# Another order of the units in the loop of a transformer block: first MLP layer behind five projection units, second attention inside the first output projection

## The edit

In the loop TensorE's order becomes: values of tile 0 and scores of tile 0, the three other value units, scores of tile 1, the transposes of the second norm, five query/key units, the four units of the first MLP layer, attention of tile 0, the second MLP layer, half of the first output projection, attention of tile 1, the other half, the sixth query/key unit, the second output projection, and the last two query/key units. The list of banks follows this order. `h1` is split into its parts tile by tile, with a semaphore for each tile, and ScalarE's and VectorE's lists are put in the new order: the four splits of the GELU come behind the statistics, the rows and the transpose of the first norm. In the first step the sixth query/key unit stands before the second output projection, and the load, the normalising and the turning of the rows for step 2 are earlier.

```diff
@@ -29,8 +29,8 @@
 
 
 
-UNITS = ["v0", "ln2t", "v1", "v2", "v3", "ff1_0", "ff1_1", "ff1_2", "ff1_3", "qk0", "qk1", "qk2", "qk3", "qk4",
-         "ff2_0", "ff2_1", "o0", "o1", "qk5", "qk6", "qk7"]
+UNITS = ["v0", "v1", "v2", "v3", "ln2t", "qk0", "qk1", "qk2", "qk3", "qk4", "ff1_0", "ff1_1", "ff1_2", "ff1_3",
+         "ff2_0", "ff2_1", "o0", "qk5", "o1", "qk6", "qk7"]
 BANK = {unit: i % 3 for i, unit in enumerate(UNITS)}
 BANK["ln1t"] = 1
 
@@ -198,10 +198,10 @@
 
         exp_made, v_made, pt_made, att_hi_made = sems("exp_made", 4), sems("v_made", 4), sem("pt_made"), sems("att_hi_made", 4)
         qk_made, gelu_made = sems("qk_made", 8), sems("gelu_made", 4)
-        h1_hi_made, h2_hi_made = sem("h1_hi_made"), sem("h2_hi_made")
+        h1_hi_made, h2_hi_made = sems("h1_hi_made", 2), sem("h2_hi_made")
 
         max_made, sub_made, sum_made, inv_made = sems("max_made", 2), sems("sub_made", 4), sems("sum_made", 2), sems("inv_made", 2)
-        scaled1, scaled2, h1_lo_made, h2_lo_made = sem("scaled1"), sem("scaled2"), sem("h1_lo_made"), sem("h2_lo_made")
+        scaled1, scaled2, h1_lo_made, h2_lo_made = sem("scaled1"), sem("scaled2"), sems("h1_lo_made", 2), sem("h2_lo_made")
         stats1_made, stats2_made = sems("stats1_made", 2), sems("stats2_made", 2)
         mv1_made, mv2_made, xn1_made, xn2_made = sem("mv1_made"), sems("mv2_made", 2), sems("xn1_made", 2), sems("xn2_made", 2)
         g_hi_made, g_lo_made, att_lo_made = sems("g_hi_made", 4), sems("g_lo_made", 4), sems("att_lo_made", 4)
@@ -327,9 +327,9 @@
             sp.wait_ge(stored, 16)
             load_res(0, Turn(1, 0))
             load_gate(gate2, 1, 0, gate2_in)
+            load_x(2, Turn(3, 2))
             for i in range(6, SMALL):
                 load_small(i)
-            load_x(2, Turn(3, 2))
             sort_features(1, 64)
             load_x(3, Turn(4, 3))
 
@@ -402,9 +402,7 @@
                 t, n = divmod(u, 2)
                 bank = BANK[f"v{u}"]
                 hold(pe, *drained[bank])
-                if u == 0:
-                    pe.wait_ge(h1_hi_made, this.made)
-                    pe.wait_ge(h1_lo_made, this.made)
+                pe.wait_ge(h1_lo_made[t], this.made)
                 tok, cols = slice(t * P, (t + 1) * P), slice(2 * INNER + n * HALF, 2 * INNER + (n + 1) * HALF)
                 three_products(dense[bank][:, :, :].rearrange("p a b -> p (a b)"),
                                [(h1_hi[:, c, tok], h1_lo[:, c, tok], wqkv_hi[:, c, cols], wqkv_lo[:, c, cols])
@@ -445,8 +443,8 @@
                 bank = BANK[f"qk{u}"]
                 hold(pe, *drained[bank])
                 if u == 0:
-                    pe.wait_ge(h1_hi_made, nxt.made)
-                    pe.wait_ge(h1_lo_made, nxt.made)
+                    for t in range(TILES):
+                        pe.wait_ge(h1_lo_made[t], nxt.made)
                 for j in range(2):
                     cols = slice((2 * u + j) * P, (2 * u + j + 1) * P)
                     three_products(dense[bank][:, j, :],
@@ -514,9 +512,10 @@
                 pe.wait_ge(w_hi_made, parts)
                 pe.wait_ge(w_lo_made, parts)
 
-            def left_by_step(this):
-
-                for u in range(5, 8):
+            def left_by_step(prev, this):
+
+                drained[BANK["o1"]] = (o_biased[1], prev.made)
+                for u in range(6, 8):
                     drained[BANK[f"qk{u}"]] = (qk_made[u], this.made)
 
             def first_step():
@@ -546,37 +545,40 @@
                 split(OUT_PARTS)
                 project_out(0, this)
                 attend(1, this)
+                project_qk(5, nxt)
                 project_out(1, this)
-                for u in range(5, 8):
+                for u in range(6, 8):
                     project_qk(u, nxt)
 
             def step(s):
                 prev, this, nxt = turns(pe, s)
                 sent = pe.snap(s * 64)
-                left_by_step(this)
+                left_by_step(prev, this)
                 values(0, this)
                 scores(0, this)
-                rows2_transposed(prev)
                 values(1, this)
-                scores(1, this)
                 values(2, this)
                 values(3, this)
+                scores(1, this)
+                rows2_transposed(prev)
+                for u in range(5):
+                    project_qk(u, nxt)
                 for u in range(4):
                     ff1(u, prev)
-                for u in range(5):
-                    project_qk(u, nxt)
                 attend(0, this, sent)
                 ff2(0, prev)
                 ff2(1, prev)
-                project_out(0, this)
+                project_out(0, this, pairs=range(0, HP))
                 attend(1, this, sent)
+                project_out(0, this, pairs=range(HP, PAIRS))
+                project_qk(5, nxt)
                 project_out(1, this)
-                for u in range(5, 8):
+                for u in range(6, 8):
                     project_qk(u, nxt)
 
             def last_step():
                 prev, this, _ = turns(pe, STEPS - 1)
-                left_by_step(this)
+                left_by_step(prev, this)
                 values(0, this)
                 scores(0, this)
                 rows2_transposed(prev)
@@ -662,6 +664,9 @@
                 act.wait_ge(whole_made, count)
                 nc.scalar.activation(dst[:, :, cols], src[:, :, cols], ACT.Copy).then_inc(made, 1)
 
+            def h1_high(t, turn):
+                high_part(h1_hi, h1, h1_made, h1_hi_made[t], turn.made, slice(t * P, (t + 1) * P))
+
             def flat(ps):
                 return ps[:, :, :].rearrange("p a b -> p (a b)")
 
@@ -729,7 +734,8 @@
                 take_pt(0, 0, this)
                 exp(1, 0, this)
                 take_pt(0, 1, this)
-                high_part(h1_hi, h1, h1_made, h1_hi_made, nxt.made)
+                for t in range(TILES):
+                    h1_high(t, nxt)
                 exp(1, 1, this)
                 split_high(V_PARTS + 6)
                 att_high(0, 0, this)
@@ -753,14 +759,24 @@
 
             def step(s):
                 prev, this, nxt = turns(act, s)
-                scores_and_values(this, prev)
+                take_v(0, this)
+                exp(0, 0, this)
+                take_v(1, this)
+                h1_high(0, nxt)
+                exp(0, 1, this)
+                take_v(2, this)
+                act.wait_ge(v_done[3], this.made)
+                h1_high(1, nxt)
                 take_v(3, this)
+                take_qk(0, nxt)
+                exp(1, 0, this)
+                take_qk(1, nxt)
                 exp(1, 1, this)
-                high_part(h1_hi, h1, h1_made, h1_hi_made, nxt.made)
+                high_part(h2_hi, h2, h2_made, h2_hi_made, prev.made)
+                for u in range(2, 5):
+                    take_qk(u, nxt)
                 for u in range(4):
                     gelus(u, prev)
-                for u in range(5):
-                    take_qk(u, nxt)
                 for t in range(TILES):
                     for b in range(2):
                         att_high(t, b, this)
@@ -800,7 +816,8 @@
 
             for i in range(Q_PARTS):
                 split_high(i)
-            high_part(h1_hi, h1, h1_made, h1_hi_made, 1)
+            for t in range(TILES):
+                h1_high(t, first)
             split_high(Q_PARTS)
 
             take_qk(0, first)
@@ -905,8 +922,8 @@
                 dve.wait_ge(hi_made, count)
                 nc.vector.tensor_tensor(lo[:, :, cols], src[:, :, cols], hi[:, :, cols].bitcast(F32), ALU.subtract).then_inc(made, 1)
 
-            def h1_low(nxt):
-                low_part(h1_lo, h1, h1_hi, h1_hi_made, h1_lo_made, nxt.made)
+            def h1_low(t, nxt):
+                low_part(h1_lo, h1, h1_hi, h1_hi_made[t], h1_lo_made[t], nxt.made, slice(t * P, (t + 1) * P))
 
             def h2_low(prev):
                 low_part(h2_lo, h2, h2_hi, h2_hi_made, h2_lo_made, prev.made)
@@ -993,29 +1010,30 @@
                 maxima(1, 1, this)
                 subtract(1, 1, this)
                 split_low(V_PARTS + 5)
-                h1_low(nxt)
+                for t in range(TILES):
+                    h1_low(t, nxt)
                 sums(1, 0, this)
                 sums(1, 1, this)
                 split_low(V_PARTS + 6)
                 att_low(0, 0, this)
                 split_low(V_PARTS + 7)
                 att_low(0, 1, this)
-                for i in range(8, 10):
-                    split_low(V_PARTS + i)
+                split_low(V_PARTS + 8)
+                far = far_turn(dve, 0)
+                ln1_stats(far, 48)
+                split_low(V_PARTS + 9)
+                ln1_rows(far)
+                turn_rows1(far)
                 split_low(V_PARTS + 10)
                 project_biased(0, this)
                 split_low(V_PARTS + 11)
                 att_low(1, 0, this)
                 att_low(1, 1, this)
-                far = far_turn(dve, 0)
```

(31 more changed lines are left out.)

## The program it belongs to

```python
mod = silu(c) @ W_mod + b_mod                      # 64 x 1536
sh_msa, sc_msa, g_msa, sh_mlp, sc_mlp, g_mlp = split(mod, 6)
x = x + g_msa * attention(layernorm(x) * (1 + sc_msa) + sh_msa)
x = x + g_mlp * (gelu((layernorm(x) * (1 + sc_mlp) + sh_mlp) @ W1 + b1) @ W2 + b2)

# attention: 16 heads of 64
q, k, v = split(h @ W_qkv, 3)                      # 256 -> 3 x 1024
attn = softmax(q k^T / 8)                          # 64 x 64 per head and sequence
out = (attn v) @ W_out + b_out                     # 1024 -> 256
```

## The kernel as it stood

| | before |
|---|---|
| time, median of 3 runs | 749.94 us |
| the profiled execution's own time | 748.24 us |
| its span in the profile | 746.4 us |
| TensorE matmuls busy | 679.0 us (91%) |
| TensorE weight loads busy | 633.5 us (85%) |
| VectorE busy | 466.3 us (62%) |
| ScalarE busy | 308.2 us (41%) |
| GpSimd busy | 235.3 us (32%) |
| mean granted TensorE clock | 0.977 of full speed |
| 16 DMA engines, mean | 90 GB/s |

### One profiled run, no edit

One profiled execution on the slowest core, in us unless ns is written; L12 is line 12 of the kernel. 1 busy time (PEld: TensorE's weight loads), 2 busy tenths in 40 slices (PEclk: granted clock), 3 DMA queues, 4 the chain that ended last, 5 costly groups with the idle time before them and its releaser, 6 DMA issues.

```text
span 746.4 us, 20485 instructions
## 1 busy us (share of the span) xinstructions
PE 679.0 (91%) x8462; PEld 633.5 (85%) x8462; DVE 466.3 (62%) x876; ACT 308.2 (41%) x537; POOL 235.3 (32%) x327
## 2 busy tenths in 40 slices
PE   6977789989899898989989898998989989898997
PEld 5876688988889798888988888898988979888897
DVE  5563755839466583856749376583946758385564
ACT  3562424426162451626336163442616245162442
POOL 2023232242333324233332424234233332323232
PEclk9999899999999999999999999999999999999999
DMA  8530242341404324050431414233140432415101
GB/s 280 159 102 18 68 127 75 104 107 56 126 28 132 79 88 117 34 152 31 126 84 68 114 35 137 67 118 93 56 126 28 129 82 84 115 40 152 32 2 43
DMA packets 98850, 67.46 MB, mean 90 GB/s; under 512 B 55056, under 2 KB 93392, under 8 KB 98832
## 3 DMA queue, kind: packets, MB, share of 16 engines
q1 hardware_dynamic: 98832, 67.21, 31.1%
HBM read 44.25 MB, written 22.94 MB: 90 GB/s over the span
## 4 chain that ended last, share of the span: by engine, by line
PE 50%; DVE 22%; DMA 12%; ACT 6%; issue 5%; SPq 3%; POOL 1%; DVEq 0%; POOLq 0%
PE dense L376 42%; DMA probs_t<-turned_rows 6%; DMA turned_rows<-xn 5%; PE att L376 5%; DVE probs L839 4%; DVE row_max L834 4%; DVE h_lo L906 4%; DVE xn L935 3%; DVE att_lo L943 3%; PE scores L376 2%; SPq L294 2%; ACT h_hi L663 2%; DVE g_hi L920 1%; ACT probs L672 1%; DVE h L876 1%
## 5 line engine op out<-in xcount | busy, mean ns | idle before, releaser
L376 PE MATMUL dense<-h_hi,wqkv_hi 128*128 128x256 f32 x512 | 148.7, 290 | 0.8 <-DVE h_lo L906 0.8
L376 PE MATMUL dense<-h_lo,wqkv_hi 128*128 128x256 f32 x512 | 145.5, 284 | 0.0
L376 PE MATMUL dense<-h_hi,wqkv_lo 128*128 128x256 f32 x512 | 145.3, 284 | 0.0
L659 ACT ACTIVATE qk<-dense 128x512 f32<-128x512 f32 x128 | 74.9, 598 | 164.0 <-PE dense L376 164.0
L1182 POOL TENSOR_TENSOR probs<-probs,row_inv 128x512 f32<-128x512 f32 x64 | 69.1, 1083 | 176.0 <-DVE row_inv L847 176.0
L376 PE MATMUL dense<-wout_hi,att_hi 128*128 128x256 f32 x256 | 79.4, 310 | 32.8 <-DVE att_lo L943 32.0
L376 PEld LDWEIGHTS dense<-h_hi,wqkv_hi 128*128 128x128 f32 x512 | 98.8, 193 | 5.6 <-ACT gelu L691 2.1
L376 PEld LDWEIGHTS dense<-h_lo,wqkv_hi 128*128 128x128 f32 x512 | 98.9, 193 | 0.0
L376 PEld LDWEIGHTS dense<-h_hi,wqkv_lo 128*128 128x128 f32 x512 | 98.8, 193 | 0.0
L659 ACT ACTIVATE att_hi<-att 128x512 fp32r<-128x512 f32 x64 | 34.8, 595 | 142.7 <-PE att L376 142.7
L376 PEld LDWEIGHTS dense<-wout_hi,att_hi 128*128 128x128 f32 x256 | 54.8, 214 | 34.7 <-issue 34.6
(11 more groups left out here) (105 smaller groups left out, 1562.7 us busy)
## 6 DMA issues: line engine op xcount, KB each, us to landing
probs_t<-turned_rows SPq DMA_DIRECT2D x112, 128.0 KB, 2.8
gate<-gate_rows SPq DMA_DIRECT2D x64, 128.0 KB, 3.1
turned_rows<-xn SPq DMA_DIRECT2D x14, 512.0 KB, 2.7
turned_rows<-probs SPq DMA_DIRECT2D x14, 512.0 KB, 2.7
x_ln<-in_x_dram SPq DMA_DIRECT2D x18, 256.0 KB, 2.9
x_res<-in_x_dram SPq DMA_DIRECT2D x16, 256.0 KB, 2.7
features<-x_ln SPq DMA_DIRECT2D x60, 64.0 KB, 2.2
h<-features SPq DMA_DIRECT2D x60, 64.0 KB, 2.5
```

The lines of the kernel that those rows point to most:

```text
L376: return nc.tensor.matmul(ps, a, b, start=start, stop=stop)
L659: nc.scalar.activation(dst, src, ACT.Copy).then_inc(made, 1)
```

## Measured

The kernel now needs 7.9% less time.

The changed kernel takes 691.89 us (4 runs, 690.98 to 692.61), the kernel before 750.93 us in the same comparison (4 runs, 748.8 to 752.75). The ratio is 0.9214, interval 0.9185 to 0.9243: 59.0 us less, where 46 were forecast.

A forecast was written before the change was run, and what follows sets the result against it. TensorE was taken to set the loop's time: 2.0 + 0.6 + 0.5 - 0.4 = 2.7 us a step, times 14 = 38 us, plus 8 us at the start, so 750 - 46 = 704 us, range 692 to 722.

The forecast's parts named there:

- its larger half: Loop, before the second output projection: the 2.1 us copy and split disappear behind other TensorE work, 2.0 us a step.
- The clock's share: Loop, behind the second attention's idle stretch: most of the low granted clock goes, by estimate 0.6 us a step on average.
- the 44.9 us that the prediction gave every step: Loop: TensorE sets the time of 14 steps of about 44.9 us each, scores to scores.
- The rest of the loop's reordering: Loop: first probabilities turned about 2 us earlier, +0.5 us a step; GELU splits behind the rows' transpose, -0.4 us.
- The wait for the transfer of the turned probabilities: Loop: no GELU splits ahead of turning the first probabilities, so the 0.5 us wait a step goes.
- The 0.4 us of new waiting in the second MLP layer: Loop: all four GELU splits now stand behind the rows' transpose, costing 0.4 us a step where the second layer starts.
- The danger named as the strongest: Loop: first layer waiting for h2's low part, second for four splits; 3.5 us late each step gives 753 us; slower 0.03.
- 8 us for the first steps: Start: next rows normalised and sent earlier, most of a 7.2 us wait and a 2 us wait go, 8 us.
- TensorE's wait for the attention's result in the first step: First step: its own 2 us wait goes too, counted within the 8 us.
- the wait of 7.2 us ahead of the scores of step 1: Start: a single TensorE wait behind the 8.9 us wait for h; most of it goes, within the 8 us.
- The last step hardly changes: Last step: hardly any change expected, with no term for it in the sum.

## Afterwards

### Why the prediction was right in direction and too small

The forecast was 704 us, 692 to 722; the kernel takes 691.89 us, just under the range.

**The main cause: TensorE no longer stands idle behind the second attention, and no longer comes out of that idle stretch at half clock.** Before, it waited 2.1 us in each step for the attention's result to be copied and split. With the second attention put inside the first output projection and one query/key unit put ahead of the second, and of the rest of the change only what that order needs (banks, VectorE's drain of the first projection), the kernel before took 706.5 us against 752.0 us, 45.5 of the 59.0 us; with that part alone taken out of the changed kernel it took 744.4 us against 691.9 us. The mechanism was forecast rightly, and so was its larger half: 2.0 us a step was said, and with this part alone periods at full clock fell from 43.4 to 41.3 us, 2.1 us.

**The clock's share was put too low; this is the largest step that failed.** The prediction took 0.6 us a step on average for the half clock behind that wait. In the profiled execution it was 0.92 us: 8 of 13 periods of the kernel before are 1.5 us longer than the others, with the same waits and a mean clock of 0.96 in place of 1.00. The 0.6 us were an estimate for which no count of the steps was given, and it does not fit the 44.9 us that the prediction gave every step: that is the length of the steps with the low clock, and the others take 43.4 us. That the low clock hangs on the idle stretch was shown by 16 useless matmuls put into it: the kernel before then had a clock of 1.00 behind it, all 13 periods at 43.3 to 43.5 us, and took 736.8 us, 15.1 us less. That is 1.1 us a step. So 8.4 us were forecast for the clock over 14 steps, and 12.9 us by the profile and 15.1 us by the medians came. The Trainium skill ("TensorE: Matmul & The Clock Gate", What's actually happening) says that the array's clock is halved by default and that activity releases it; the trace agrees, with a stretch at a granted clock of 0.60 behind an idle time of 2.1 us, which at two levels of 1.2 and 2.4 GHz is mostly the lower one.

**The rest of the loop's reordering was taken as +0.5 and -0.4 us, 0.1 us in all; it gave 0.4 us.** The wait for the transfer of the turned probabilities (0.5 us a step) went as forecast. The 0.4 us of new waiting in the second MLP layer, because four GELU splits now come in a row, was 0.24 us (two idle pieces of 0.12 us), and a wait of 0.3 us for the GELU, which the forecast left out, went too. At full clock TensorE's idle time in a step is 0.26 us now and was 2.84 us. The danger named as the strongest, that the first and second layer would wait 3.5 us in each step, did not come. In the step that begins at 390.99 us, the first of the four low parts is ready at 413.88 us, ahead of the second layer's start at 414.27; the next come 1.06 us apart, and TensorE starts on each 0.15 us after it is done. So the layer's first products run at VectorE's pace, and a longer split there would be paid in full; that is argued from these times and was not tried.

**The start gave more, the end took some.** The forecast was 8 us for the first steps. When SyncE issues the `x_res` load of step 2 (it issues one in each step), the changed kernel is 13.9 us ahead (104.8 against 118.6 us), 10.4 us of it beyond one step's usual gain. Moving the first step's early loading, normalising and sending of the rows back costs 7.9 us (699.8 us), so this one piece is the larger part; TensorE's wait for the attention's result in the first step, which the forecast took as 2 us, fell from 2.1 to 0.5 us. The forecast counted the wait of 7.2 us ahead of the scores of step 1, and not the low clock behind it, 0.58 over the next 5 us of the kernel before:

```profile
80.00:85.00 5.00, 5.00 (x73) 4.26 (x73) 4.41 (x8) 2.45 (x5) 1.04 (x1) 0.58 0.10 31
```

In these 5 us half speed costs about 2 us by estimate (5.0 x 0.42). "The last step hardly changes" was wrong. Its order is untouched, but the list that gives each unit its PSUM bank is shared with the loop, and in it the second value unit now has the bank of the second norm's transposes. In the last step these two follow each other, so that TensorE waits 2.8 us for VectorE to drain the bank and is mostly at half clock behind it (a granted clock of 0.64 over 4.7 us); from its first scores to the end the last step is 4.2 us longer. With the two units swapped there the kernel took 688.6 us, 3.3 us less.

In the two profiles: 3.48 us a step over 14 steps is 48.7 us (38 forecast), the start 10.4 us (8 forecast), and the end, from the last step's `x_res` load, -2.7 us (0 forecast; it is not the 4.2 us above, as that load stands 1.5 us closer to the scores after the change); together 56.4 us, the difference of the spans. The medians differ by 2.6 us more, since the profiled execution of the kernel before was 2.7 us under its median. Its mean granted clock was 0.977; of the 14 others that have a clock on record, five at 0.970 took 751.8 to 753.0 us and nine at 0.973 or 0.975 took 749.4 to 752.2 us. So the 2.6 us are most likely one or two more steps with the low clock, at 1.5 us each, and the clock's share in the median is nearer the 1.1 us a step of the useless matmuls than 0.92; no trace of those executions shows it.

### What to carry to other kernels

A wait of the bounding engine is worth more than its length where the clock falls behind it: read the periods of all steps one by one, and if equal steps come in two lengths, compare the granted clock, since the mean of the few windows that one happens to read is no measure of how often it falls. To hide a copy and a split of 2.1 us it was enough to put 2.9 us of other units of the same engine between the producer and its reader; half of them left 0.5 us, which cost 0.7 us a step and no clock. And a table of buffers that several code paths share must be gone through for each of them: a rotation made for the loop can put neighbours of the last pass into the same buffer. The Trainium skill ("Perfetto Trace Analysis", Matmuls) advises that independent groups of matmuls rotate through different PSUM banks; the 2.8 us wait of the last step, 3.3 us with the low clock behind it, is what one missed rotation cost here.

### What the runs showed of the hardware that was not expected

**More work, less time.** Sixteen useless matmuls (2.2 us) in the idle stretch of each step made the kernel before 15.1 us faster, as the clock stayed at 1.00.

**How often the clock falls is not fixed by the idle stretch.** The same 2.1 us behind the same attention brought a low clock in 8 of 13 steps of the kernel before and in 11 of 13 with the rest of the change in place (a 44.5 us period there, against 43.0 us). Behind about 0.5 us it fell in none. The 8 and the 11 are of one execution each, and executions of the kernel before differ too: 748.2 us at a mean granted clock of 0.977, up to 753.0 us at 0.970, where the other kernel has 0.968. So the count need not be a property of either kernel. What decides in which steps the clock falls was not tried.

**VectorE's work got shorter by being moved.** Its busy time fell from 466.3 to 441.4 us with the same work (only `h1`'s low part is made in two halves now). The split of the GELU's low part takes 1.0 us in the mean before and 0.69 us after. Before, in VectorE's and GpSimd's timelines of one step:

```profile
402.09 0.69 DVE L925 TENSOR_TENSOR g_lo<-gelu,g_hi 128x512 fp32r<-128x512 f32 x1
...
403.94 1.42 DVE L925 TENSOR_TENSOR g_lo<-gelu,g_hi 128x512 fp32r<-128x512 f32 x1
...
406.51 1.41 DVE L925 TENSOR_TENSOR g_lo<-gelu,g_hi 128x512 fp32r<-128x512 f32 x1
```

```profile
403.69 1.12 POOL L1182 TENSOR_TENSOR probs<-probs,row_inv 128x512 f32<-128x512 f32 x1 [3.58 <-DVE row_inv L847]
406.27 1.11 POOL L1182 TENSOR_TENSOR probs<-probs,row_inv 128x512 f32<-128x512 f32 x1 [1.46 <-DVE row_inv L847]
```

The two splits of 1.4 us start while GpSimd multiplies the probabilities, the one of 0.69 us does not. After the change the four stand behind all of GpSimd's normalising, and the group's line in VectorE's list is

```profile
L942 DVE TENSOR_TENSOR g_lo<-gelu,g_hi 128x512 fp32r<-128x512 f32 x64 | 44.3, 692 | 2.2
```

20.2 us of the 24.9 us are in this one group (64.5 us before). The Trainium skill ("SBUF — State Buffer", Who interferes with whom) says that a VectorE instruction with two inputs from SBUF contends with a GpSimd instruction that reads SBUF, and the trace agrees: 1.42 us beside such an instruction, 0.69 us without. In the kernel before none of TensorE's waits is put down to these splits; that they cost it time is not shown.
